# Halving the last block's context pieces between the tiles' finishing steps, centring the last tile on VectorE, and moving up the first slot's root and low part

## The chip, the cores and the metric

The kernel runs on one core of one Trainium2 chip. The metric is device time in microseconds (us) of one execution; three runs of the kernel before are at hand. One more execution was profiled, and every row below is from it. Engines: PE is TensorE, DVE is VectorE, ACT is ScalarE, POOL is GpSimd, SP is SyncE, which here only issues DMAs.

## What is computed

Two decoder layers, each a gated cross-attention replacement and a gated feed-forward part, on 2048 tokens of width 512. Cut to what matters:

```
x = x + tanh(g_xattn[0]) * experts(layernorm(x), token_ids, ctx)     # 4 experts, each token goes to one
x = x + tanh(g_ffn[0])   * rmsnorm(fp4_ffn(layernorm(x)))            # weights dequantised from 4 bits
x = x + tanh(g_xattn[1]) * fp8_matmul(layernorm(x), ctx)             # ctx and input rounded to fp8
x = x + tanh(g_ffn[1])   * ternary_ffn(layernorm(x))                 # weights in {-1, 0, 1}, activations int8

def _fp8_quant_dequant(x):
    amax = jnp.max(jnp.abs(x))
    scale = FP8_E4M3_MAX / jnp.maximum(amax, EPS)
    q = jnp.clip(x * scale, -FP8_E4M3_MAX, FP8_E4M3_MAX).astype(jnp.float8_e4m3fn)
    return q.astype(jnp.float32) / scale
```

The fp8 rounding needs the largest entry of its whole input, so the third line can only begin when the largest entry of all 16 token tiles after the second line is known.

## The kernel before

The program is three blocks one after the other, with a barrier of all engines between them. Each engine has its own list of instructions, written out by hand, and runs it in order; engines wait for each other by semaphores.

**Stage 1** (`stage1`, the experts) sorts the tokens by expert and works on 19 slots of 128 tokens. GpSimd gathers each slot's rows with an indirect DMA (`gather`, L309), four ahead (`RING`). For a slot, VectorE takes mean and variance (`statistics`, L571 and L576), GpSimd makes a first guess of the inverse root by a power (L339 and L341), VectorE refines it and writes the normalised rows (`normalise`, L616 to L626), ScalarE takes the high half of each number (`high_part`, L365), VectorE the rest (`low_part`, L594), PE transposes both (L458), ScalarE copies the result out of PSUM (`evacuate_x`, L377), and PE multiplies with the expert (`product`, L447 to L449). Ahead of that the four expert matrices are split into a high half (ScalarE, L358) and a low half (`split_context`, VectorE, L563); the first product waits for all four. Beside the slots runs a chain that expands the 4-bit weights of stage 2 in 19 chunks: SP loads packed words (L260), VectorE shifts and masks them (`shift_and_mask`, L602 and L604), ScalarE writes the weights (`words_to_weights`, L404). SP starts the first of these loads when the fourth gather has landed:

```
        sp.wait_ge(gathered[RING - 1], 16)
        sp.dma_start(scale_in[:], gu_scales).then_inc(scales_in, 16)
        for c in range(RING):
            load_words(c)
```

On ScalarE the first chunk's `words_to_weights` stands ahead of the first slot's `gate` and of the second slot's `evacuate_x`, for which PE's second product waits.

**Stage 2** (`stage2`, the 4-bit feed-forward) works on 4 blocks of 4 token tiles. In a block, PE runs 11 hidden groups `f` (gate and up products in four parts `k`, L1097 and L1098), with rescaling between the parts by ScalarE (L991, L996) and VectorE (`scale_both`, L1226). VectorE's `hidden` (L1234) writes the group's product, GpSimd's `hidden` (L909, L911) splits it into two halves for PE. Then PE runs the down product of each tile (`down`, L1138 to L1140, 33 matmuls). For each tile ScalarE takes the sum of squares (`square`, L1028), VectorE `mean_square` (L1312), GpSimd a power (`rms`, L915), VectorE `finish` (L1318 to L1328: coefficient, new rows, mean and variance), GpSimd `centre` (L921), VectorE `reach` (L1332, the largest centred entry). The down products of a block's third and fourth tile wait for the `finish` of its first and second. After a block GpSimd's `deviations` (`pool_rsqrt`, L700, eight small instructions) makes the inverse roots of its four tiles.

Between these steps the matrix `ctx` is rounded to fp8 in 8 pieces (`context`): four VectorE instructions into the one pair of buffers `scaled`, `magic` (L1302, L1304, L1306, L1308), then one on GpSimd (L932). A piece's first instruction waits until GpSimd is done with the piece before it (`piece_quantised`). Which piece goes where is a table by block: those in the first list stand in the loop over `f`, after the group that `QUANTISE_AT` names; those in the second list after the loop.

```
QUANTISED = (((), ()), ((), (0,)), ((), (1,)), ((2,), (3, 4, 5, 6, 7)))
QUANTISE_AT = ((), (), (), (8,))
```

In the last block, piece 2 is in the loop, and pieces 3, 4 and 5 stand ahead of the `mean_square` of tiles 12, 13 and 14, pieces 6 and 7 ahead of that of tile 15. **Stages 3 and 4** (`stages34`) begin with the largest entry over all tiles (L1824 on), and the tensor engine's work there waits for it.

Of the kernel before, what the change touches and what calls it, by code (L numbers as in the profile page):

```python
# [26 lines left out]
NT = TOK // P  # L27
# [35 lines left out]
BT = 4  # L63
BLOCKS = NT // BT
# [14 lines left out]
QUANTISED = (((), ()), ((), (0,)), ((), (1,)), ((2,), (3, 4, 5, 6, 7)))  # L79
QUANTISE_AT = ((), (), (), (8,))  # L80
RING = 4
# [33 lines left out]
def stage1(core, scope, x, tok, ctx_t, packed, scales, gu_scales, g_xattn, g_ffn, rows):  # L115
# [167 lines left out]
    def _(pool):  # L283
# [34 lines left out]

        pool.wait_ge(sorted_, 1)
        for s in range(RING):  # L320
            gather(s)
# [8 lines left out]
        for i in STEPS:  # L330
            if (c := chunk_of(i, 0)) is not None and WORDS[c][0] >= GU:
                if (s := slot_of(i, 2)) is not None:
                    pool.wait_ge(xn_done, s + 1)
                low_words(c)
            if (s := slot_of(i, 3)) is not None:
                pool.wait_ge(var_done, s + 1)
                if s > 0:
                    pool.wait_ge(rs_done, s)
                pool.tensor_tensor(var_eps[:], mean_var[:, 1:2], core.const[:, 0:1], ALU.add).then_inc(guess_step, 1)  # L339
                pool.wait_ge(guess_step, 2 * s + 1)  # L340
                pool.tensor_tensor(rs_guess[:], var_eps[:], core.neg_half[:, 0:1], ALU.pow).then_inc(guess_step, 1)  # L341
            if (s := slot_of(i, 6)) is not None and s >= RING:
                gather(s)
            if (s := slot_of(i, -3)) is not None:
                scatter(s)
# [149 lines left out]
    def _(dve):  # L495
# [151 lines left out]
        normalise(0)  # L647
        split_context(3)
        low_part(0)
# [53 lines left out]
def stage2(core, scope, x, rows, staged):  # L703
# [179 lines left out]
    def _(pool):  # L883
# [61 lines left out]
        for b in range(BLOCKS):  # L945
            last = b == BLOCKS - 1
            if b > 0:
                rms(BT * b - 1)
                centre(BT * b - 1)
            for f in range(F2):  # L950
                if not last and f == BT + 2:
                    guess(b + 2)
                hidden(b, f)
                if b > 0 and f == 1:
                    deviations(b - 1)
                if f in QUANTISE_AT[b]:
                    context(QUANTISED[b][0][QUANTISE_AT[b].index(f)])
            if not last:
                low(b, 0)
                low(b, 1)  # L960
            for t in range(BT - 1):
                rms(BT * b + t)
                centre(BT * b + t)
                if not last and t < 2:
                    low(b, t + 2)
                for p in QUANTISED[b][1][t:t + 1]:
                    context(p)
        for p in QUANTISED[BLOCKS - 1][1][BT - 1:]:
            context(p)
        rms(NT - 1)  # L970
        centre(NT - 1)
# [215 lines left out]
    def _(dve):  # L1187
# [108 lines left out]
        def context(p):  # L1296
# [7 lines left out]
            dve.tensor_scalar(magic.bitcast(I32), scaled.bitcast(I32), EXPONENT, None, ALU.bitwise_and).then_inc(quant, 1)  # L1304
            dve.wait_ge(quant, 3 * p + 1)
            dve.tensor_scalar(magic, magic, FP8_LEAST, FP8_MAGIC, ALU.max, ALU.mult).then_inc(quant, 1)  # L1306
            dve.wait_ge(quant, 3 * p + 2)
            dve.scalar_tensor_tensor(scaled, scaled, -FP8_MAX, magic, ALU.max, ALU.add).then_inc(quant, 1)  # L1308

# [42 lines left out]
        for b in range(BLOCKS):  # L1352
            last = b == BLOCKS - 1
            for f, k in parts(b):
# [21 lines left out]
                if f in QUANTISE_AT[b]:  # L1376
                    context(QUANTISED[b][0][QUANTISE_AT[b].index(f)])
# [6 lines left out]
            if last:  # L1384
                for t in range(BT):
                    for p in QUANTISED[b][1][t:t + 1 + t // (BT - 1)]:
                        context(p)
                    mean_square(BT * b + t)
                    finish(BT * b + t)
                    reach(BT * b + t)  # L1390
                continue
# [674 lines left out]
```

## Time and profile before

| what | us |
|---|---|
| three runs: lowest, median, highest | 779.67, 779.89, 780.15 |
| the profiled execution's own time | 781.48 |
| its span, first to last instruction | 779.7 |
| busy in the span: PE, DVE, ACT, POOL | 651.8, 594.9, 481.7, 422.5 |
| last block's down products on PE end | 503.49 |
| stage 2's last instruction (POOL) ends | 530.96 |
| stage 3's first instruction (DVE) begins | 531.97 |
| granted TensorE clock, mean | 0.941 |

A time in a row of the trace counts from the span's start. A row of the timeline has the start, the duration, engine, line, operation, what it writes and reads, and in brackets how long the engine sat idle before it and which instruction ended that. Where an engine is busy half of the time in a stretch in which the others are idle too, the time there is a chain that goes from one engine to the other and back, and what counts is the length of the chain, not the busy time of either.

### The profile page before, as it was taken

Reading aid. Unit: us, or ns where it says so; the run is one execution under the profiler, and the core shown is the slowest. Engines: PE = TensorE matmul, PEld = TensorE weight load, DVE = VectorE, ACT = ScalarE, POOL = GpSimd, SP = SyncE. Lnnn points to the kernel's source line nnn. Section 1 sums busy time; section 2 is a strip of 40 time slices with the busy share of each in tenths; the row PEclk is TensorE's granted clock in tenths of the full one; section 3 lists DMA queues with packets and bytes.
Section 4 is the critical chain, followed back from the end, with each engine's and each line's share of the span. In section 5 each row is a group of like instructions: output and inputs, shape, how many; then the busy total and the mean of one; then the engine's idle time right before and its main releaser. Section 6 shows DMA issues by size and latency. Waiting matters only on the chain. (4 is left out here: it accounts for less than half of the span.)

```text
span 779.7 us, 11572 instructions
## 1 busy us (share of the span) xinstructions
PE 651.8 (84%) x3397; PEld 302.0 (39%) x3443; DVE 594.9 (76%) x1049; ACT 481.7 (62%) x728; POOL 422.5 (54%) x518
## 2 busy tenths in 40 slices
PE   1699999837998899889989898804799999999997
PEld 0255555413343344333434343302344444444443
DVE  7788888426785777787877777654799999999874
ACT  5388877506965587547743582102578787887863
POOL 3455576334543366545635475444367767677640
PEclk9799999968999999899989899956999999999999
DMA  6466973149755501541152020001000000000001
GB/s 243 122 192 184 279 215 100 59 88 276 196 167 167 208 1 55 189 162 54 55 187 84 28 82 27 1 0 54 0 14 15 27 14 13 27 13 27 14 15 41
DMA packets 23654, 72.05 MB, mean 92 GB/s; under 512 B 3000, under 2 KB 4024, under 8 KB 22968
## 3 DMA queue, kind: packets, MB, share of 16 engines
q1 hardware_dynamic: 18136, 56.27, 22.7%
q0 software_dynamic: 5472, 15.21, 7.4%
q8 instruction: 24, 0.39, 0.2%
q14 instruction: 22, 0.18, 0.1%
HBM read 62.29 MB, written 9.18 MB: 92 GB/s over the span
## 5 line engine op out<-in xcount | busy, mean ns | idle before, releaser
L1097 PE MATMUL s_ps_gu<-s_xt,gu 128*128 128x512 f16 x352 | 137.6, 391 | 14.4 <-DVE s_ps_gu L1226 13.0
L1098 PE MATMUL s_ps_gu<-s_xt,gu 128*128 128x512 f16 x352 | 136.8, 389 | 0.0
L991 ACT ACTIVATE s_ps_gu<-s_ps_gu,gu_ratio 128x512 f32<-128x512 f32 x88 | 58.2, 661 | 31.3 <-PE s_ps_gu L1098 31.3
L1226 DVE TENSOR_TENSOR s_ps_gu<-s_ps_gu,gu_ratio 128x1024 f32<-128x1024 f32 x44 | 54.1, 1231 | 29.8 <-PE s_ps_gu L1098 29.8
L1139 PE MATMUL s_ps_gu<-down_lo,s_hh 128*128 128x512 bf16 x173 | 68.6, 396 | 0.4
L909 POOL CAST s_hh<-s_h 128x512 bf16<-128x512 f32 x44 | 39.0, 885 | 54.1 <-DVE s_h L1234 53.9
L1140 PE MATMUL s_ps_gu<-down_hi,s_hl 128*128 128x512 bf16 x172 | 68.0, 396 | 0.2
L1138 PE MATMUL s_ps_gu<-down_hi,s_hh 128*128 128x512 bf16 x168 | 66.8, 398 | 0.9 <-POOL s_hl L911 0.7
L1740 PE MATMUL s_ps_g<-tern,s_xqt 128*128 128x512 fp8e4 x256 | 66.5, 383 | 1.0 <-ACT s_xqt L1656 0.9
L1740 PE MATMUL s_ps_u<-tern,s_xqt 128*128 128x512 fp8e4 x256 | 66.6, 383 | 0.0
L1097 PEld LDWEIGHTS s_ps_gu<-s_xt,gu 128*128 128x128 bf16 x352 | 34.9, 99 | 80.0 <-DVE s_ps_gu L1226 18.2
L996 ACT ACTIVATE s_ps_gu<-s_ps_gu,gu_ratio 128x512 f32<-128x512 f32 x88 | 58.1, 661 | 0.6 <-PE s_ps_gu L1098 0.6
L1785 PE MATMUL s_ps<-tern,s_hqt 128*128 128x512 fp8e4 x256 | 57.9, 379 | 0.7 <-issue 0.7
L911 POOL TENSOR_TENSOR s_hl<-s_h,s_hh 128x512 f16<-128x512 f32 x44 | 51.7, 1175 | 3.5
L1849 DVE SCALAR_TENSOR_TENSOR s_h<-s_ps_u,s_up_scale,s_sg 128x512 f32<-128x512 f32 x64 | 47.9, 749 | 7.2 <-PE s_ps_u L1740 2.5
L921 POOL TENSOR_SCALAR s_centred<-resid,x_mean_var 128x512 f32<-128x512 f32 x16 | 27.2, 1700 | 40.5 <-DVE x_mean_var L1328 40.5
L1098 PEld LDWEIGHTS s_ps_gu<-s_xt,gu 128*128 128x128 bf16 x352 | 35.1, 100 | 32.8 <-issue 3.0
L1617 ACT ACTIVATE s_sg<-s_ps_g,s_gate_scale 128x512 f32<-128x512 f32 x64 | 43.4, 678 | 4.0 <-PE s_ps_g L1740 3.1
L1977 DVE TENSOR_SCALAR s_hq<-s_h,s_h_abs 128x1024 f32<-128x1024 f32 x32 | 42.6, 1370 | 1.5
L1234 DVE SCALAR_TENSOR_TENSOR s_h<-s_ps_gu,gu_ratio,s_sg 128x512 f32<-128x512 f32 x44 | 32.9, 747 | 12.1 <-ACT s_sg L1004 11.2
L1004 ACT ACTIVATE s_sg<-s_ps_gu,gu_ratio 128x512 f32<-128x512 f32 x44 | 30.3, 688 | 15.6 <-PE s_ps_gu L1098 15.1
L1854 DVE TENSOR_REDUCE s_h_abs<-s_h 128x1 f32<-128x1024 f32 x32 | 38.9, 1215 | 0.6
(281 smaller groups left out, 1584.4 us busy)
## 6 DMA issues: line engine op xcount, KB each, us to landing
stage<-staged SPq DMA_DIRECT2D x52, 512.0 KB, 3.8
s_last_slot<-staged SPq DMA_DIRECT2D x12, 512.0 KB, 4.1
tern<-packed SPq DMA_DIRECT2D x11, 512.0 KB
stage<-ctx_t SPq DMA_DIRECT2D x4, 1024.0 KB, 9.9
out<-resid SPq DMA_DIRECT2D x16, 256.0 KB, 2.0
resid<-x SPq DMA_DIRECT2D x3, 1024.0 KB, 12.6
resid<-rows_after_experts POOLq DMA_DIRECT2D x3, 1024.0 KB, 13.8
tern<-packed SPq DMA_DIRECT2D x8, 352.0 KB
```

The lines of the kernel that those rows point to most:

```text
L911: pool.tensor_tensor(hl[:, f, :], h[:, n % HRING, :], hh[:, f, :], ALU.subtract).then_inc(hl_done, 1)
L991: act.activation(ps_g[:, f % BANKS, :], ps_g[:, f % BANKS, :], ACT.Copy, scale=core.gu_ratio[:, f, k:k + 1])\
L996: act.activation(ps_u[:, f % BANKS, :], ps_u[:, f % BANKS, :], ACT.Copy, scale=core.gu_ratio[:, F2 + f, k:k + 1])\
L1097: pe.matmul(bank, core.gu[:, cols], x_hi, start=(k == 0), stop=False, skip_group_check=True)
L1098: return pe.matmul(bank, core.gu[:, cols], x_lo, start=False, stop=True, skip_group_check=True)
L1138: pe.matmul(ps_y[t % 2], h_hi, core.down_hi[:, cols], start=(f == 0), stop=False)
L1139: pe.matmul(ps_y[t % 2], h_hi, core.down_lo[:, cols], start=False, stop=False)
L1140: mm = pe.matmul(ps_y[t % 2], h_lo, core.down_hi[:, cols], start=False, stop=(f == F2 - 1))
L1226: dve.tensor_tensor(ps_gu[:, f % BANKS], ps_gu[:, f % BANKS], ratio, ALU.mult).then_inc(scaled_by_dve, 1)
L1740: mm = pe.matmul(bank[c % 2][:], xqt[:, k, :], core.tern[:, matrix, k * I4 + c * D:k * I4 + (c + 1) * D], start=(k == 0), stop=(k == KT - 1))
L1785: mm = pe.matmul(ps_4[:], hqt[:, i // 8, (i % 8) * P:(i % 8 + 1) * P], core.tern[:, 2, i * D:(i + 1) * D], start=(i == 0), stop=(i == I4 / ...
L1849: dve.scalar_tensor_tensor(h[:, c, :], ps_u[c % 2][:], up_scale[:], sg[:, c % 2, :], ALU.mult, ALU.mult).then_inc(h_done, 1)
```

## The change

It has four parts. (1) In stage 1 the first slot's power on GpSimd (`guess`) is moved from behind the fourth gather to behind the second; the lines L339 and L341 are L323 and L325 now. (2) In stage 1 VectorE's `low_part(0)` is moved from behind the fourth `split_context` to directly behind `normalise(0)`. (3) In stage 2 `context` is cut into `context_exponent` (first two VectorE instructions) and `context_magic` (last two). In the last block pieces 2 and 3 stand in the loop, their halves behind groups 7 and 8, 9 and 10; piece 4 is whole behind the loop; of pieces 5, 6 and 7 the second half stands between `mean_square` and `finish` of tiles 12, 13 and 14, and the first half of the next one between `finish` and `reach`. GpSimd's part of each follows its `rms` and goes ahead of its `centre`. (4) The last tile is centred by VectorE. PE, ScalarE and SP keep their order. Cut to the core:

```diff
-QUANTISED = (((), ()), ((), (0,)), ((), (1,)), ((2,), (3, 4, 5, 6, 7)))
-QUANTISE_AT = ((), (), (), (8,))
+QUANTISED = (((), ()), ((), (0,)), ((), (1,)), ((2, 3), (4, 5, 6, 7)))
+EXPONENT_AT = ((), (), (), (7, 9))
...
         pool.wait_ge(sorted_, 1)
-        for s in range(RING):
-            gather(s)
+        gather(0)
+        gather(1)
+        guess(0)
+        gather(2)
+        gather(3)
...
         normalise(0)
+        low_part(0)
         split_context(3)
-        low_part(0)
...
-                if f in QUANTISE_AT[b]:
-                    context(QUANTISED[b][0][QUANTISE_AT[b].index(f)])
+                if f - 1 in EXPONENT_AT[b]:
+                    context(QUANTISED[b][0][EXPONENT_AT[b].index(f - 1)])
...
+            if last:
+                context(QUANTISED[b][1][0])
             for t in range(BT - 1):
                 rms(BT * b + t)
+                if last:
+                    context(QUANTISED[b][1][t + 1])
                 centre(BT * b + t)
...
         rms(NT - 1)
-        centre(NT - 1)
         deviations(BLOCKS - 1)
...
-                if f in QUANTISE_AT[b]:
-                    context(QUANTISED[b][0][QUANTISE_AT[b].index(f)])
+                if f in EXPONENT_AT[b]:
+                    context_exponent(QUANTISED[b][0][EXPONENT_AT[b].index(f)])
+                if f - 1 in EXPONENT_AT[b]:
+                    context_magic(QUANTISED[b][0][EXPONENT_AT[b].index(f - 1)])
...
             if last:
-                for t in range(BT):
-                    for p in QUANTISED[b][1][t:t + 1 + t // (BT - 1)]:
-                        context(p)
+                between = QUANTISED[b][1][1:]
+                context(QUANTISED[b][1][0])
+                context_exponent(between[0])
+                for t in range(BT - 1):
                     mean_square(BT * b + t)
+                    context_magic(between[t])
                     finish(BT * b + t)
+                    if t + 1 < len(between):
+                        context_exponent(between[t + 1])
                     reach(BT * b + t)
+                mean_square(NT - 1)
+                finish(NT - 1)
+                dve.wait_ge(out_var_done, NT)
+                dve.wait_ge(reach_done, NT - 1)
+                dve.tensor_scalar(centred[:], core.resid[:, NT - 1, :], core.x2_mean_var[:, NT - 1, 0:1], None, ALU.subtract)\
+                    .then_inc(centred_done, 1)
+                reach(NT - 1)
                 continue
```

GpSimd at the start of stage 1 (`resid<-x,gather_i` is a gather, `var_eps` and `rs_guess` the two instructions of the power), before:

```order
L309 DMA resid<-x,gather_i 128x512 [waits sorted]
L309 DMA resid<-x,gather_i 128x512 x3
L339 TENSOR_TENSOR var_eps<-mean_var,const 128x1 [waits var_done]
L341 TENSOR_TENSOR rs_guess<-var_eps,neg_half 128x1 [waits guess_step]
L339 TENSOR_TENSOR var_eps<-mean_var,const 128x1 [waits rs_done,var_done]
```

and now:

```order
L309 DMA resid<-x,gather_i 128x512 [waits sorted]
L309 DMA resid<-x,gather_i 128x512
L323 TENSOR_TENSOR var_eps<-mean_var,const 128x1 [waits var_done]
L325 TENSOR_TENSOR rs_guess<-var_eps,neg_half 128x1 [waits guess_step]
L309 DMA resid<-x,gather_i 128x512 x2
```

The third and fourth gather now stand behind the power, and so behind the wait for the first slot's variance.

VectorE in one tile of the last block, from its mean square to the next tile's (`s_single` are columns of one small tile: sums, guesses, coefficients), before:

```order
L1312 TENSOR_SCALAR s_single<-s_single 128x1 [waits s2_sumsq_done]
L1318 SCALAR_TENSOR_TENSOR s_single<-s_single 128x1 [waits s2_rms_guessed]
L1320 TENSOR_SCALAR s_single<-s_single 128x1 [waits s2_rms_step]
L1322 SCALAR_TENSOR_TENSOR s_single<-s_single,gates 128x1 [waits s2_rms_step]
L1324 SCALAR_TENSOR_TENSOR resid<-s_ps_gu,s_single,resid 128x512 [waits s2_coef_done]
L1326 BN_STATS s_out_stats<-resid 128x6 [waits s2_x2_done]
L1328 BN_AGGR x_mean_var<-s_out_stats 128x2 [waits s2_out_stats_done]
L1332 TENSOR_REDUCE x_reach<-s_centred 128x1 [waits s2_centred_done]
L1302 TENSOR_SCALAR s_scaled_magic<-stage,c_scale 128x1024 [waits s2_piece_quantised,s2_limit_done,s2_staged_in0]
L1304 TENSOR_SCALAR s_scaled_magic<-s_scaled_magic 128x1024 [waits s2_piece_left]
L1306 TENSOR_SCALAR s_scaled_magic<-s_scaled_magic 128x1024 [waits s2_quant]
L1308 SCALAR_TENSOR_TENSOR s_scaled_magic<-s_scaled_magic 128x1024 [waits s2_quant]
```

and now:

```order
L1328 TENSOR_SCALAR s_single<-s_single 128x1 [waits s2_sumsq_done]
L1318 TENSOR_SCALAR s_scaled_magic<-s_scaled_magic 128x1024 [waits s2_quant]
L1320 SCALAR_TENSOR_TENSOR s_scaled_magic<-s_scaled_magic 128x1024 [waits s2_quant]
L1334 SCALAR_TENSOR_TENSOR s_single<-s_single 128x1 [waits s2_rms_guessed]
L1336 TENSOR_SCALAR s_single<-s_single 128x1 [waits s2_rms_step]
L1338 SCALAR_TENSOR_TENSOR s_single<-s_single,gates 128x1 [waits s2_rms_step]
L1340 SCALAR_TENSOR_TENSOR resid<-s_ps_gu,s_single,resid 128x512 [waits s2_coef_done]
L1342 BN_STATS s_out_stats<-resid 128x6 [waits s2_x2_done]
L1344 BN_AGGR x_mean_var<-s_out_stats 128x2 [waits s2_out_stats_done]
L1311 TENSOR_SCALAR s_scaled_magic<-stage,c_scale 128x1024 [waits s2_piece_quantised,s2_limit_done,s2_staged_in2]
L1313 TENSOR_SCALAR s_scaled_magic<-s_scaled_magic 128x1024 [waits s2_piece_left]
L1348 TENSOR_REDUCE x_reach<-s_centred 128x1 [waits s2_centred_done]
```

The piece's second half (L1318, L1320 of the changed file) lies between the mean square and the finish, the next piece's first half (L1311, L1313) between the finish and the reach.

GpSimd behind the last block's loop (`stage<-s_scaled_magic` is a piece, `s_centred` the centring), before:

```order
L915 TENSOR_TENSOR s_single<-s_single,neg_half 128x1 [waits s2_ms_done]
L921 TENSOR_SCALAR s_centred<-resid,x_mean_var 128x512 [waits s2_reach_done,s2_out_var_done]
L932 TENSOR_TENSOR stage<-s_scaled_magic 128x1024 [waits s2_quant]
L915 TENSOR_TENSOR s_single<-s_single,neg_half 128x1 [waits s2_ms_done]
L921 TENSOR_SCALAR s_centred<-resid,x_mean_var 128x512 [waits s2_reach_done,s2_out_var_done]
```

and now:

```order
L939 TENSOR_TENSOR stage<-s_scaled_magic 128x1024 [waits s2_quant] x2
L922 TENSOR_TENSOR s_single<-s_single,neg_half 128x1 [waits s2_ms_done]
L939 TENSOR_TENSOR stage<-s_scaled_magic 128x1024 [waits s2_quant]
L928 TENSOR_SCALAR s_centred<-resid,x_mean_var 128x512 [waits s2_reach_done,s2_out_var_done]
L922 TENSOR_TENSOR s_single<-s_single,neg_half 128x1 [waits s2_ms_done]
```

Pieces 3 and 4 stand ahead of the first tile's power, and each later piece between a tile's power and its centring.

## Rows read from the trace of the kernel before

**Rows 1.** Busy time by stretch, last block's tail (us and count each; then clock, DMA):

```profile
478.47:503.49 25.02, 24.91 (x114) 10.99 (x113) 16.15 (x29) 2.06 (x6) 11.43 (x8) 1.00 0.00 1
503.49:531.97 28.48, 0.00 (x0) 0.00 (x0) 13.68 (x25) 0.69 (x2) 13.42 (x14) 0.58 0.00 0
```

**Rows 2.** Groups by line, 478.47 to 531.97: count | busy, mean ns | idle before:

```profile
L932 POOL TENSOR_TENSOR stage<-s_scaled_magic 128x1024 bf16<-128x1024 f32 x5 | 11.7, 2346 | 7.4 <-DVE s_scaled_magic L1308 7.4
L1308 DVE SCALAR_TENSOR_TENSOR s_scaled_magic<-s_scaled_magic 128x1024 f32<-128x1024 f32 x5 | 6.1, 1225 | 0.2
...
L1302 DVE TENSOR_SCALAR s_scaled_magic<-stage,c_scale 128x1024 f32<-128x1024 f32 x4 | 3.0, 753 | 7.8 <-POOL stage L932 7.8
```

**Rows 3.** Timeline of VectorE in the tail (start, duration):

```profile
482.97 0.15 DVE L1312 TENSOR_SCALAR s_single<-s_single 128x1 f32<-128x1 f32 x1
...
493.68 0.15 DVE L1312 TENSOR_SCALAR s_single<-s_single 128x1 f32<-128x1 f32 x1
494.51 0.22 DVE L1318 SCALAR_TENSOR_TENSOR s_single<-s_single 128x1 f32<-128x1 f32 x1 [0.68 <-POOL s_single L915]
...
498.60 0.69 DVE L1332 TENSOR_REDUCE x_reach<-s_centred 128x1 f32<-128x512 f32 x1 [1.70 <-POOL s_centred L921]
...
521.15 0.15 DVE L1312 TENSOR_SCALAR s_single<-s_single 128x1 f32<-128x1 f32 x1
...
526.43 0.18 DVE L1328 BATCH_NORM_AGGREGATE x_mean_var<-s_out_stats 128x2 f32<-128x6 f32 x1
```

**Rows 4.** Timeline of GpSimd at the end of stage 2:

```profile
526.72 1.57 POOL L921 TENSOR_SCALAR s_centred<-resid,x_mean_var 128x512 f32<-128x512 f32 x1 [2.53 <-DVE x_mean_var L1328]
...
530.76 0.20 POOL L700 TENSOR_TENSOR x_rs<-s_x_work,s_x_guess 128x4 f32<-128x4 f32 x1
```

**Rows 5.** Timeline of PE in the last block's loop:

```profile
474.22 0.39 PE L1097 MATMUL s_ps_gu<-s_xt,gu 128*128 128x512 f16 x1 [1.94 <-DVE s_ps_gu L1226]
```

**Rows 6.** Timeline of VectorE, two instructions beside GpSimd's in earlier blocks:

```profile
337.65 1.14 DVE L1259 TENSOR_SCALAR s_below<-stage,s_w_half 128x1024 bf16<-128x1024 f32 x1
...
412.48 3.19 DVE L1266 SCALAR_TENSOR_TENSOR tern<-stage,s_w_half,s_below 128x1024 fp8e4<-128x1024 f32 x1
```

**Rows 7.** Timeline of GpSimd at the same places:

```profile
337.28 1.98 POOL L921 TENSOR_SCALAR s_centred<-resid,x_mean_var 128x512 f32<-128x512 f32 x1 [2.53 <-DVE x_mean_var L1328]
...
411.78 2.80 POOL L932 TENSOR_TENSOR stage<-s_scaled_magic 128x1024 bf16<-128x1024 f32 x1
```

**Rows 8.** One line of stage 4 (durations ns: least, median, most):

```profile
L1968 DVE TENSOR_TENSOR s_h_abs<-s_h_abs x16: 158/924/1107, 565.6 to 767.8; 128x1 f32<-128x1 f32 x16
```

**Rows 9.** Timeline of VectorE at the start of stage 1:

```profile
18.85 2.26 DVE L563 SCALAR_TENSOR_TENSOR c_lo<-stage,c_hi 128x2048 f16<-128x2048 f32 x1
22.84 0.22 DVE L616 SCALAR_TENSOR_TENSOR newton<-rs_guess,var_eps 128x1 f32<-128x1 f32 x1 [1.73 <-POOL rs_guess L341]
...
32.39 0.75 DVE L602 TENSOR_SCALAR tern<-tern,shift 128x1024 int32<-128x1024 int32 x1 [0.97 <-DMA tern<-packed]
```

**Rows 10.** Timeline of GpSimd at the start of stage 1:

```profile
19.24 2.69 POOL L309 DMA_INDIRECT resid<-x,gather_i  x1 [0.30 <-issue]
21.96 0.20 POOL L339 TENSOR_TENSOR var_eps<-mean_var,const 128x1 f32<-128x1 f32 x1
...
28.73 1.01 POOL L309 DMA_INDIRECT resid<-x,gather_i  x1 [0.18 <-issue]
30.87 0.60 POOL L339 TENSOR_TENSOR var_eps<-mean_var,const 128x1 f32<-128x1 f32 x1 [1.13 <-DVE mean_var L576]
```

**Rows 11.** Timeline of SP's queue, its first DMA behind the fourth gather:

```profile
24.95 0.33 SPq L266 DMA_DIRECT2D scale_in<-gu_scales  x1
```

**Rows 12.** Timeline of ScalarE, first chunk of weights:

```profile
33.90 1.06 ACT L404 ACTIVATE gu<-tern 128x1024 bf16<-128x1024 f16 x1 [3.28 <-DVE tern L604]
```

**Rows 13.** Timeline of PE, in the first product and at the second's start:

```profile
29.62 0.63 PE L448 MATMUL ps_z<-c_lo,xt 128*128 x1
...
36.50 0.39 PE L447 MATMUL ps_z<-c_hi,xt 128*128 x1 [2.04 <-ACT xt L377]
```

More of the change, by code:

```diff
@@ L317, in scatter, with guess @@
                 .then_inc(scattered[s % XOUTS], 16)
-        pool.wait_ge(sorted_, 1)
-        for s in range(RING):
-            gather(s)
+        def guess(s):
+            pool.wait_ge(var_done, s + 1)
+            if s > 0:
+                pool.wait_ge(rs_done, s)
+            pool.tensor_tensor(var_eps[:], mean_var[:, 1:2], core.const[:, 0:1], ALU.add).then_inc(guess_step, 1)
+            pool.wait_ge(guess_step, 2 * s + 1)
+            pool.tensor_tensor(rs_guess[:], var_eps[:], core.neg_half[:, 0:1], ALU.pow).then_inc(guess_step, 1)
+        pool.wait_ge(sorted_, 1)
+        gather(0)
[3 more added lines that the diff above has]
+        gather(3)
         def low_words(c):
@@ L335, in _ @@
             if (s := slot_of(i, 3)) is not None:
-                pool.wait_ge(var_done, s + 1)
                 if s > 0:
[L338 to L341, printed above, removed]
+                    guess(s)
             if (s := slot_of(i, 6)) is not None and s >= RING:
@@ L965, in _ @@
                     low(b, t + 2)
-                for p in QUANTISED[b][1][t:t + 1]:
-                    context(p)
-        for p in QUANTISED[BLOCKS - 1][1][BT - 1:]:
-            context(p)
+                if not last:
+                    for p in QUANTISED[b][1][t:t + 1]:
+                        context(p)
         rms(NT - 1)
-        centre(NT - 1)
         deviations(BLOCKS - 1)
@@ L1294, in context_scale, with context_exponent @@
             dve.tensor_scalar(core.c_scale[:], core.c_max[:, 0:1], FP8_MAX, None, ALU.mult).then_inc(limit_done, 1)
-        def context(p):
+        def context_exponent(p):
             piece = landed(dve, ("quantise", CONTEXT, p))
@@ L1304, in context, with context_magic @@
             dve.tensor_scalar(magic.bitcast(I32), scaled.bitcast(I32), EXPONENT, None, ALU.bitwise_and).then_inc(quant, 1)
+        def context_magic(p):
             dve.wait_ge(quant, 3 * p + 1)
@@ L1308, in context @@
             dve.scalar_tensor_tensor(scaled, scaled, -FP8_MAX, magic, ALU.max, ALU.add).then_inc(quant, 1)
+        def context(p):
+            context_exponent(p)
+            context_magic(p)
         def mean_square(n):
@@ L1384, in _ @@
             if last:
-                for t in range(BT):
-                    for p in QUANTISED[b][1][t:t + 1 + t // (BT - 1)]:
-                        context(p)
+                between = QUANTISED[b][1][1:]
+                context(QUANTISED[b][1][0])
+                context_exponent(between[0])
+                for t in range(BT - 1):
                     mean_square(BT * b + t)
+                    context_magic(between[t])
                     finish(BT * b + t)
+                    if t + 1 < len(between):
+                        context_exponent(between[t + 1])
                     reach(BT * b + t)
+                mean_square(NT - 1)
[5 more added lines that the diff above has]
+                reach(NT - 1)
                 continue
```

## The prediction

> **What bounds the kernel now.** I read the busy time by stretch first, then the groups by line of the stretch that looks empty, then its timelines. The reader is to see that the last block ends in a hole: from 503.49 to 531.97 PE does nothing, and VectorE and GpSimd are each busy for under half of the time [rows 1]. The groups say why: GpSimd's step of a piece (2.35 us) waits for VectorE's L1308, and VectorE's next piece waits for GpSimd's step [rows 2]. It is one chain that goes back and forth. A tile's turn in it is the 10.71 us between two mean squares, 482.97 and 493.68 [rows 3]. It consists of mean square, root and finish (to 496.90, which is 498.60 less the wait of 1.70: 3.22 us, of it 2.39 from L1318 on), centring and reach (to 499.3: 2.4), the wait for GpSimd's piece (1.7) and the next piece's four instructions (3.4: L1302 0.75, L1308 1.23 [rows 2], so 0.7 for each of the two between). The last tile's mean square stands at 521.15 and its variance is ready at 526.61 [rows 3]; centring and eight small GpSimd instructions end stage 2 at 530.96 [rows 4]. All of it is on the path, since stage 3 waits for the barrier.
>
> At the other end of the program I read the timelines of all engines up to 40 us. There VectorE waits 0.97 us for packed words [rows 9], ScalarE for VectorE's mask [rows 12], and PE's second product for ScalarE's copy behind it [rows 13]. SP starts those loads only when the fourth gather has landed, at 24.95 [rows 11].
>
> **What holds what.** The change puts GpSimd's and VectorE's steps side by side, so it matters whether they run side by side. They often don't. L1266, of the kind and size of L1308 (1.23), takes 3.19 us and ends 1.1 after GpSimd's piece, which ran from 411.78 to 414.58 [rows 2, 6, 7]. A VectorE instruction on one number per partition has a median of 924 ns, with 158 where GpSimd is idle [rows 8]. In the other direction, GpSimd's L339 takes 0.60 where it meets VectorE's low part, which has two inputs in SBUF, and 0.20 alone [rows 10], and the fourth gather 2.69, until 0.82 after the third split's end (18.85 + 2.26 = 21.11), against 1.01 [rows 9, 10]. So I take it that a VectorE instruction with two SBUF inputs and a GpSimd instruction that reads SBUF exclude each other. L1318 and L1322 of the finish are such instructions.
>
> **Tail, first part: the loop.** The halves fit between the groups better than a whole piece, and the 1.94 us for which PE waited for `scale_both` [rows 5] go. But piece 3 is paid in the loop too. GpSimd does piece 2 behind group 8, until about 474.1; the first half of piece 3, held by GpSimd's two instructions of group 9, ends near 476.8, group 10's `hidden` near 477.4, the second half near 479.6, GpSimd's group 10 at 480.6 and its piece 3 at 483.0. So PE's first down product ends only some 0.6 us earlier. Then piece 4 stands whole: 3.4 + 0.1 on VectorE (486.5), 2.35 + 0.1 on GpSimd (489.0), then the first half of piece 5, 1.5: the first mean square comes at **490.5** instead of 482.97, 7.5 us later.
>
> **Tail, second part: a tile's turn.** From a mean square: 0.1, then the second half, 0.7 + 1.23, with the root on GpSimd hidden beside it: 2.05. Now GpSimd has its piece step and VectorE the finish, and both start at once. L1318 gets in first; L1322 then waits until the step ends, some 2.2 later, and 1.95 of finish are left: 4.15 in all, instead of 2.39. Behind it centring and the next first half meet. The nearest row is GpSimd's centring beside two VectorE instructions of the same kind: 1.98 instead of 1.57, the second of the two taking 1.14, where L1302 of its kind takes 0.75 [rows 2, 4, 6, 7]. So 0.1 + 1.98 + 0.7 for the reach = 2.75. A turn is 2.05 + 4.15 + 2.75 = **8.95** us. Tiles 13 and 14 come at 499.5 and 508.4; tile 14 has no first half behind it (8.6), so tile 15's mean square stands at 517.0 (521.15 before).
>
> **Tail, third part: the last tile.** No piece stands before it: 3.22 to its variance, 520.3 (526.61 before; 2.9 of its 5.46 was the root behind GpSimd's piece 7). VectorE centres it, and GpSimd goes straight to the eight small instructions, 2.7 (530.96 less the centring's end at 528.29), held some 0.5 by VectorE's centring at the start: 523.6. **The tail gains 530.96 − 523.6 = 7.4 us.** Bounds: with nothing held, the first mean square is at 488.5 and the turn 6.7 (2.05, GpSimd's 2.35, centring and reach), so the end 514.5, a gain of 16.4; with the root also held behind the second half (0.5 a tile, of the 0.83 from mean square to L1318 [rows 3]) and the first half waiting out the centring (0.85, two tiles), a gain of 4.2. I take 7.4, since the rows on small and large instructions both show the hold. PE's down products of tiles 14 and 15 now wait for the finish of tiles 12 and 13 (495.8 and 504.8); at 7.2 us each (33 at 0.218: 24.91 over 114 [rows 1]) they end at 503.0 and 512.0, before the mean squares that need them.
>
> **Head.** GpSimd now turns to the root at about 19, when the variance is there, instead of 21.96 [rows 10], but the third split holds it until 21.11 [rows 9]; so it is done at 21.8 and VectorE goes on 1.0 us earlier (it waited 1.73). With the low part in front of the fourth split, PE transposes slot 0 some 2.4 us earlier and begins the first product 2.4 earlier. None of it reaches the path, because the second product waits for the words. And these are later: gathers 2 and 3 start at 22.0 and 23.3, and the fourth ends at 24.3 (1.01 each, 0.3 between) instead of 21.93; SP goes on at 27.3, and words, VectorE's mask, ScalarE and PE's second product follow, 2.3 later. PE stands idle longer before it; after its idle time in this place matmuls take 0.63 instead of 0.39 [rows 13], the lower of its two levels (1.2 GHz), and I add 0.6. **The head loses 2.9 us**, and nothing gives it back, since PE is then full for the rest of the stage. Bounds: 1.0 if the root isn't held (gather 3 ends at 23.2), 6.4 if the fourth gather is caught behind the fourth split (ends at 27.4).
>
> **Sum.** −7.4 + 2.9 = −4.5. The profiled execution's own time is 781.48, so 777.0; the median of the runs is 1.6 lower, so **775.4**.
>
> **Rivals.**
> (1) The finish isn't held by GpSimd's piece (its instructions are small, and no row shows L1318 or L1322 beside a step of GpSimd). Then a turn is 1.75 shorter, three times: 770.2. Against it: rows 8. Chance 0.12.
> (2) The first half's second instruction waits out the whole centring: 0.85 in two turns, 777.1. Against it: the 1.14 of rows 6, beside a centring of 1.98. Chance 0.12. The Trainium skill's page "SBUF — State Buffer", section "Who interferes with whom", states it so: the ports that VectorE and GpSimd share are held for the whole instruction, and the other one fully blocks. By that rule the sum would be −2.8 instead of −4.5; the row speaks for less.
> (3) The fourth gather is caught behind the fourth split, 3.1 later still: 778.5, hardly a change. For it: the gather of rows 10 that was caught; against it: VectorE stands idle when this one starts. Chance 0.08.
> (4) Slower: PE's clock. PE is new in standing idle for 7 us, between the down products of tiles 13 and 14. If it then runs both remaining products at the lower level, at 0.43 a matmul, they take 14.2 each: the product of tile 14 ends at 510.0, that of tile 15 at 524.2, and the last mean square comes at 525.1 instead of 517.0. The tail then loses 0.6, and the time is 783.4. It decides from the point where the two products together take over 4.9 us longer than I take. For it: the 0.63 of rows 13; against it: that stretch had pauses between the products, this has none. Chance 0.06.
>
> **How the numbers follow.** The forecast has 0.62; its own range, with the bounds of head and tail, is 771.5 to 778.5. About 0.2% (1.6 us) is what a measurement can tell. Nearly all of the forecast, rival 1 and most of rival 2 are faster by more than that, rival 3 lies about at the edge, rival 4 is slower: faster 0.80, within 0.2% 0.13, slower 0.07. The range of 8 in 10 goes from 768.5 (rival 1 with the smaller loss at the head) to 779.0.
>
> **What would show it.** In the profile of the changed kernel: L1338 (the old L1322) takes about 2 us in tiles 12 to 14 and 0.22 in tile 15 (else rival 1); mean squares 9 us apart; L1313 about 1.1 between finish and reach (else rival 2); stage 2's last instruction 7 us nearer to the loop's end; SP's first load near 27.3 and PE's second product near 39. The prediction is wrong if the words land no later, if a turn is not between 8 and 10 us, or if PE's last product ends behind the mean square that waits for it.

## The result

The changed kernel takes 775.54 us (median of 5 runs, 773.65 to 776.04), the kernel before 780.15 (5 runs, 779.67 to 781.08). The ratio is 0.9936, with a 95% interval from 0.9921 to 0.9951: faster by 0.64%, 5.0 us (3.8 to 6.2). The profiled execution is the one of 775.54, its span 773.8.

### The tail, after

First the busy time of the stretches that answer to [rows 1] (us and count of PE, PE's loads, VectorE, ScalarE and GpSimd; then granted clock and DMA):

```profile
481.60:498.19 16.59, 8.03 (x37) 3.45 (x37) 10.27 (x15) 1.38 (x4) 9.35 (x5) 0.90 0.00 0
498.19:514.50 16.31, 16.31 (x66) 6.74 (x66) 14.90 (x23) 0.69 (x2) 9.91 (x6) 0.89 0.00 1
514.50:526.53 12.03, 0.04 (x1) 0.00 (x0) 6.75 (x14) 0.69 (x2) 5.33 (x10) 0.68 0.00 0
```

PE's hole at the end is 12 us long instead of 28. Over half of PE's work there (66 of the 114 matmuls of [rows 1]) has moved behind a new hole: the last two down products now wait for the tiles. PE, the first matmul behind the hole and the first at the upper clock again:

```profile
498.19 0.61 PE L1147 MATMUL s_ps_gu<-down_hi,s_hh 128*128 128x512 bf16 x1 [7.21 <-DVE resid L1340]
...
501.94 0.38 PE L1147 MATMUL s_ps_gu<-down_hi,s_hh 128*128 128x512 bf16 x1
```

VectorE is busy for 14.90 of the 16.31 us beside these products, but the timeline tells what it is busy with. VectorE, tile 12 and the first instruction of tile 13, then the last tile:

```profile
492.85 0.15 DVE L1328 TENSOR_SCALAR s_single<-s_single 128x1 f32<-128x1 f32 x1
492.96 0.69 DVE L1318 TENSOR_SCALAR s_scaled_magic<-s_scaled_magic 128x1024 f32<-128x1024 f32 x1
493.69 1.22 DVE L1320 SCALAR_TENSOR_TENSOR s_scaled_magic<-s_scaled_magic 128x1024 f32<-128x1024 f32 x1
494.83 0.21 DVE L1334 SCALAR_TENSOR_TENSOR s_single<-s_single 128x1 f32<-128x1 f32 x1
495.08 0.15 DVE L1336 TENSOR_SCALAR s_single<-s_single 128x1 f32<-128x1 f32 x1
495.27 2.08 DVE L1338 SCALAR_TENSOR_TENSOR s_single<-s_single,gates 128x1 f32<-128x1 f32 x1
...
499.01 0.75 DVE L1311 TENSOR_SCALAR s_scaled_magic<-stage,c_scale 128x1024 f32<-128x1024 f32 x1
499.80 1.06 DVE L1313 TENSOR_SCALAR s_scaled_magic<-s_scaled_magic 128x1024 int32<-128x1024 int32 x1
501.35 0.69 DVE L1348 TENSOR_REDUCE x_reach<-s_centred 128x1 f32<-128x512 f32 x1 [0.50 <-POOL s_centred L928]
501.96 0.14 DVE L1328 TENSOR_SCALAR s_single<-s_single 128x1 f32<-128x1 f32 x1
...
519.49 0.14 DVE L1328 TENSOR_SCALAR s_single<-s_single 128x1 f32<-128x1 f32 x1
...
520.76 0.22 DVE L1338 SCALAR_TENSOR_TENSOR s_single<-s_single,gates 128x1 f32<-128x1 f32 x1
...
522.75 0.52 DVE L1417 TENSOR_SCALAR s_centred<-resid,x_mean_var 128x512 f32<-128x512 f32 x1
```

L1338 works on one number per partition. It takes 2.08 us in tile 12 (2.09 and 2.08 in tiles 13 and 14) and 0.22 in tile 15, behind which no piece stands. GpSimd's timeline shows what it meets:

```profile
495.00 2.34 POOL L939 TENSOR_TENSOR stage<-s_scaled_magic 128x1024 bf16<-128x1024 f32 x1 [0.94 <-DVE s_scaled_magic L1320]
499.18 2.14 POOL L928 TENSOR_SCALAR s_centred<-resid,x_mean_var 128x512 f32<-128x512 f32 x1 [1.85 <-DVE x_mean_var L1344]
...
522.79 0.20 POOL L707 TENSOR_TENSOR s_x_ve<-x_mean_var,const 128x4 f32<-128x4 f32 x1 [2.51 <-DVE x_mean_var L1344]
...
525.32 0.20 POOL L707 TENSOR_TENSOR x_rs<-s_x_work,s_x_guess 128x4 f32<-128x4 f32 x1
```

L1338 ends at 497.35, GpSimd's piece step at 497.34: it was held to the end of it. A turn is 492.85 to 501.96, 9.11 us (then 9.05 and 8.48), where it was 10.71 [rows 3]. The last GpSimd instruction ends at 525.52 instead of 530.96 [rows 4].

### The head, after

SP's queue, then GpSimd, VectorE, ScalarE and PE:

```profile
27.35 0.33 SPq L266 DMA_DIRECT2D scale_in<-gu_scales  x1
27.73 2.86 SPq L260 DMA_DIRECT2D tern<-packed  x4
```

```profile
19.00 2.14 POOL L323 TENSOR_TENSOR var_eps<-mean_var,const 128x1 f32<-128x1 f32 x1 [2.27 <-DVE mean_var L583]
...
23.28 0.95 POOL L309 DMA_INDIRECT resid<-x,gather_i  x1 [0.30 <-issue]
...
28.73 1.00 POOL L309 DMA_INDIRECT resid<-x,gather_i  x1 [0.18 <-issue]
```

```profile
35.77 0.75 DVE L609 TENSOR_SCALAR tern<-tern,shift 128x1024 int32<-128x1024 int32 x1 [4.34 <-DMA tern<-packed]
```

```profile
37.28 1.06 ACT L411 ACTIVATE gu<-tern 128x1024 bf16<-128x1024 f16 x1 [6.65 <-DVE tern L611]
```

```profile
39.88 0.60 PE L454 MATMUL ps_z<-c_hi,xt 128*128 x1 [7.77 <-ACT xt L384]
```

SP's loads are 2.40 later (24.95 in [rows 11]), VectorE's words, ScalarE's copy and PE's second product 3.38 (32.39, 33.90 and 36.50 in [rows 9, 12, 13]). The third product starts at 46.58 instead of 42.63, 3.95 later.

### Where the time went

Followed along the program, the second kernel is 3.95 later at the third product, 2.51 later at the `hidden` of the last block's group 7 (466.76 against 464.25), 5.44 earlier at the first instruction of stage 3 (526.53 against 531.97) and 5.94 earlier at the end. So the head lost 3.95, 1.44 of it came back ahead of the tail, the tail gained 7.95, and stages 3 and 4 0.5. The runs differ by less than these two executions, 5.0 us (3.8 to 6.2): the kernel before was profiled in an execution 1.3 us above its median.

The 1.44 came back in one place. PE pauses 2.92 us ahead of the last block's group 0 and starts again at 433.55 before and at 437.67 after. The windows around it, of the kernel before:

```profile
432.00:436.00 4.00, 2.45 (x6) 0.89 (x7) 3.17 (x8) 1.19 (x2) 0.57 (x1) 0.59 0.46 133
436.00:440.00 4.00, 4.00 (x12) 1.48 (x11) 2.84 (x5) 1.10 (x3) 1.76 (x2) 0.56 0.01 2
440.00:444.00 4.00, 4.00 (x20) 1.71 (x19) 2.38 (x4) 3.56 (x7) 1.66 (x3) 1.00 0.00 0
```

and of the changed one:

```profile
436.00:440.00 4.00, 2.33 (x6) 0.89 (x7) 3.17 (x8) 1.07 (x2) 0.57 (x1) 0.63 0.42 133
440.00:444.00 4.00, 4.00 (x19) 1.72 (x17) 3.19 (x5) 2.70 (x6) 2.51 (x3) 0.95 0.01 2
```

PE starts again 4.1 us later, and yet the granted clock is back at its upper level at about 440 in both. The matmuls follow each other at 0.43 us, the lower level, from 433.55 to 439.5 in the kernel before and from 437.67 to 440.5 in the changed one: 12 go through in a window of mostly lower clock, 19 or 20 in one of upper. The work on PE is the same, and the experiments show it go either way: behind the same pause of 2.92 us the lower level lasts 5.9 us in `head_as_before` and 2.5 in `words_after_second`. So I don't count it as a saving of the change.

### The profile page after: what moved, and what is told of

It is laid out like the page before. It is cut to its first block and busy times, and to the rows that moved or that the text cites. A ratio compares the mean times of both kernels' runs of the same rounds, so it can differ in the third digit from the quotient of the medians.

```text
span 773.8 us, 11618 instructions
## 1 busy us (share of the span) xinstructions
PE 654.0 (85%) x3443; PEld 301.0 (39%) x3443; DVE 599.8 (78%) x1050; ACT 481.3 (62%) x728; POOL 424.7 (55%) x517
## 5 line engine op out<-in xcount | busy, mean ns | idle before, releaser
L1147 PE MATMUL s_ps_gu<-down_hi,s_hh 128*128 128x512 bf16 x176 | 70.1, 398 | 9.2 <-DVE resid L1340 7.2
L918 POOL TENSOR_TENSOR s_hl<-s_h,s_hh 128x512 f16<-128x512 f32 x44 | 53.4, 1214 | 3.5
```

Source lines behind the costliest of these rows:

```text
L918: pool.tensor_tensor(hl[:, f, :], h[:, n % HRING, :], hh[:, f, :], ALU.subtract).then_inc(hl_done, 1)
L1147: pe.matmul(ps_y[t % 2], h_hi, core.down_hi[:, cols], start=(f == 0), stop=False)
```

## The experiments

Eleven kernels, each in five rounds (4 to 12 runs) beside the kernel before. Ratios are to the kernel before; "from after" is the difference to the changed kernel's 0.9936, in us of the 780.

| kernel | median us | ratio, 95% interval | from after |
|---|---|---|---|
| head_as_before | 772.99 | 0.9895 (0.9876 to 0.9915) | −3.2 |
| head_alone | 785.18 | 1.0048 (1.0034 to 1.0062) | |
| one_input_finish | 771.71 | 0.9879 (0.9861 to 0.9897) | −4.4 |
| last_centre_gpsimd | 777.27 | 0.9960 (0.9946 to 0.9973) | +1.9 |
| low_alone_moved | 772.38 | 0.9905 (0.9890 to 0.9920) | −2.4 |
| root_alone_moved | 777.65 | 0.9969 (0.9958 to 0.9980) | +2.6 |
| words_after_second | 773.05 | 0.9912 (0.9899 to 0.9926) | −1.9 |
| combo | 767.75 | 0.9835 (0.9818 to 0.9851) | −7.9 |
| whole_pieces | 779.39 | 0.9988 (0.9976 to 1.0001) | +4.1 |
| combo_words_third | 765.59 | 0.9807 (0.9791 to 0.9824) | −10.1 |
| fifth_gather_later | 774.90 | 0.9922 (0.9899 to 0.9946) | −1.1 |

### What the head costs

`head_as_before`: the changed kernel with the head of the kernel before.

```diff
-        gather(0)
-        gather(1)
-        guess(0)
-        gather(2)
-        gather(3)
+        for s in range(RING):
+            gather(s)
...
-                if s > 0:
-                    guess(s)
+                guess(s)
...
+        split_context(3)
         low_part(0)
-        split_context(3)
```

> The changed kernel with its head put back: root of slot 0 behind the four gathers, low part behind the fourth split. My theory: the words are loaded only when the fourth gather has landed, and the change made that 2.4 us later and the first load 1.0 longer, so PE's second product started 3.4 later, of which 2.5 was left at the last block. Put back, the second product starts at 36.5 again and the time is 2.5 to 3.4 shorter than the changed kernel's 775.5: 772.1 to 773.0. Rival: the later start is absorbed further on (the 1.4 that came back between 440 and 445 is the rule), then 774.5 to 775.5.

`head_alone` is the opposite, the kernel before with these edits the other way round.

> The kernel before with nothing but the two moves at the head. My theory: slower than before by 2.5 to 3.4 us, 782.6 to 783.5, with the second product near 39.9. Rival (the head's loss is absorbed): 780 to 781. Rival (the low part's move helps when the tail isn't changed): below 780.

Put back, the head gives 3.2 us (0.41% of 780); alone it costs 0.48%, 3.7 us (2.7 to 4.8), with the second product at 39.89. That is at the upper end of the 2.5 to 3.4 us expected, or above it. Both rivals fall: the loss isn't absorbed, and the low part's move doesn't make up for it. The tail without the head is 0.9895, 8.2 us; 8.2 less 3.7 is 4.5, and the two together gave 5.0, well inside the intervals: they add.

Which of the two moves costs it? `low_alone_moved` undoes the first two pieces of the diff above, `root_alone_moved` the third.

> The changed kernel with the root of slot 0 behind the four gathers again; the low part stays ahead of the fourth split. My theory: the head's loss is the two gathers behind the root and nothing else, so the words land as early as before (SP near 25.0, PE's second product near 36.6) and the time is that of the changed kernel with its whole head put back, 771.5 to 773.5. Rival: the low part ahead of the split costs something by itself, 774 or above.

> The changed kernel with the low part behind the fourth split again; the root of slot 0 stays between the gathers. My theory: it keeps the whole loss, SP near 27.3, second product near 39.9, 775 to 776. Rival: the low part's move is what costs, 772 to 773.

The root's move costs it. With the low part moved alone the second product starts at 36.41 and the time is that of `head_as_before` (0.9905 and 0.9895 overlap). But the low part isn't idle: without it the root's move is worse than in the changed kernel, 0.9969, which I hadn't expected (775 to 776; 777.65 came). GpSimd in `root_alone_moved`, the third and fourth gather:

```profile
21.99 1.00 POOL L309 DMA_INDIRECT resid<-x,gather_i  x1 [0.18 <-issue]
23.30 2.94 POOL L309 DMA_INDIRECT resid<-x,gather_i  x1 [0.30 <-issue]
```

and VectorE beside it:

```profile
23.14 2.27 DVE L570 SCALAR_TENSOR_TENSOR c_lo<-stage,c_hi 128x2048 f16<-128x2048 f32 x1
```

This is the prediction's rival 3 in the flesh. The fourth split starts 0.16 us ahead of the fourth gather, ends at 25.41, and the gather ends 0.83 behind it, at 26.24; SP goes on at 29.28, and the second product starts at 41.29, 1.41 later than in the changed kernel. The rest of the 2.6 us I haven't traced. In the changed kernel VectorE waits 0.70 for ScalarE's copy ahead of the low part, the split starts at 24.51 only, and the gather is through at 24.23. The move that I costed at nothing keeps the gather clear by 0.28 us.

### Why the words were 1.0 us later still

The first words took 8.04 us from SP's issue to VectorE (27.73 to 35.77), against 7.07 before (25.32 to 32.39). The fifth gather, at 28.73 in both, now comes 1.0 behind that issue instead of 3.4. The 8.04 is one draw: the five profiles with this whole head have 7.35 to 8.44 (7.9 on average), three with the old one 7.07 to 7.54 (7.3), so some 0.6 of the 1.0 comes again. `fifth_gather_later`:

```diff
-            if (s := slot_of(i, 6)) is not None and s >= RING:
+            if (s := slot_of(i, 6)) is not None and s > RING:
+                if s == RING + 1:
+                    gather(RING)
                 gather(s)
```

> The changed kernel with its fifth gather, which GpSimd issued at 28.73, 1.0 us behind SP's first load of words, issued behind the next slot's root instead, near 32. My theory: that gather's rows share the DMA engines with the first words and make their landing 7.9 us long on average (8.0, 7.8, 7.9, 8.4, 7.4 in the five profiles with the changed head) instead of 7.3 (7.1, 7.3, 7.5 with the old one, where the gather comes 3.4 behind). Then VectorE takes the words 7.0 to 7.4 after SP's issue, near 34.9, and the time falls by 0.5 to 1: 774.5 to 775. Rival: the load is longer for another reason, 7.9 again and 775.5; or the fifth gather, landing near 42, makes slot 4 late, 776 or above.

The gather goes out at 32.07, and the words come 6.23 us after SP's issue at 27.60:

```profile
33.83 0.75 DVE L611 TENSOR_SCALAR tern<-tern,shift 128x1024 int32<-128x1024 int32 x1 [2.60 <-DMA tern<-packed]
```

The 6.23 is below all eight of these, and the landing gets shorter as the gather comes later (1.0, 3.4 and 4.5 us behind the issue), so I take the gather for the cause, though on one profile. The second product starts at 37.94, 1.94 earlier. The time says little, as the interval holds 0.9936. The profiled execution is 2.15 us ahead of the changed kernel's at 320, 1.06 at 440 (VectorE's `scale_both` there) and not ahead at 445, the place where the changed kernel got 1.44 back. Here the lower level lasted from 436.3 to 442.2, as long as in the kernel before:

```profile
436.00:440.00 4.00, 3.74 (x9) 1.34 (x10) 2.52 (x9) 1.32 (x2) 1.13 (x2) 0.50 0.43 131
440.00:444.00 4.00, 4.00 (x15) 1.61 (x14) 2.53 (x3) 2.26 (x4) 2.41 (x3) 0.72 0.00 2
```

### Must the words wait for the gathers?

`words_after_second`:

```diff
-        sp.wait_ge(gathered[RING - 1], 16)
+        sp.wait_ge(gathered[1], 16)
```

> The changed kernel, but SP waits for the second gather (landed at 19.2) instead of the fourth (27.3) before it loads the words. My theory: the words' landing sets the second product, so the words are there near 27, VectorE's mask follows its low part of slot 1 at 31.4 without a wait, and the second product starts near 35.2 instead of 39.9: 4.7 earlier, 770 to 772. Rival: the words and gathers 2 and 3 share the DMA engines, slots 2 and 3 come later by what the words gain, and the time stays within 1 us of 775.5.

Between the two. SP loads at 19.64, and the words cost VectorE no wait; but the third gather, issued at 21.99, lands at 32.58 instead of 25.41, and VectorE's statistics of slot 2 now wait 2.62 us for it. The second product starts at 38.12, 1.76 earlier, not 4.7.

### What holds the finish

`one_input_finish`:

```diff
-            dve.scalar_tensor_tensor(rms_work, rms_guess, ms, rms_guess, ALU.mult, ALU.mult).then_inc(rms_step, 1)
+            dve.tensor_scalar(rms_work, rms_guess, ms, rms_guess, ALU.mult, ALU.mult).then_inc(rms_step, 1)
...
-            dve.scalar_tensor_tensor(coef, rms_work, core.gates[:, 2:3], rms_guess, ALU.mult, ALU.mult).then_inc(coef_done, 1)
+            dve.tensor_scalar(coef, rms_work, core.gates[:, 2:3], rms_guess, ALU.mult, ALU.mult).then_inc(coef_done, 1)
```

> The changed kernel; in the finish of a tile the two instructions that read two tensors in SBUF (guess and guess, work and guess) read one tensor and two per-partition scalars instead, same values. My theory: two tensor inputs in SBUF are what GpSimd's piece step excludes; then L1338 takes 0.15 to 0.25 us in tiles 12 to 14 instead of 2.08, a turn 7.2 to 7.5 instead of 9.05, and the time falls by about 5: 770 to 771. Rival 1: L1340, with one input in PSUM and one in SBUF, is held instead: a turn of 8.6 or more, 774 or above. Rival 2: what holds is the reading of SBUF as such, however many inputs: no change, 775.5.

VectorE in tile 12, up to tile 13's mean square:

```profile
493.01 0.15 DVE L1328 TENSOR_SCALAR s_single<-s_single 128x1 f32<-128x1 f32 x1
...
495.00 0.27 DVE L1334 TENSOR_SCALAR s_single<-s_single 128x1 f32<-128x1 f32 x1
495.30 0.15 DVE L1336 TENSOR_SCALAR s_single<-s_single 128x1 f32<-128x1 f32 x1
495.49 0.27 DVE L1338 TENSOR_SCALAR s_single<-s_single,gates 128x1 f32<-128x1 f32 x1
495.80 0.75 DVE L1340 SCALAR_TENSOR_TENSOR resid<-s_ps_gu,s_single,resid 128x512 f32<-128x512 f32 x1
...
497.65 1.18 DVE L1311 TENSOR_SCALAR s_scaled_magic<-stage,c_scale 128x1024 f32<-128x1024 f32 x1
498.86 0.97 DVE L1313 TENSOR_SCALAR s_scaled_magic<-s_scaled_magic 128x1024 int32<-128x1024 int32 x1
499.76 0.67 DVE L1348 TENSOR_REDUCE x_reach<-s_centred 128x1 f32<-128x512 f32 x1
500.35 0.14 DVE L1328 TENSOR_SCALAR s_single<-s_single 128x1 f32<-128x1 f32 x1
```

and GpSimd beside it:

```profile
495.17 2.35 POOL L939 TENSOR_TENSOR stage<-s_scaled_magic 128x1024 bf16<-128x1024 f32 x1 [0.95 <-DVE s_scaled_magic L1320]
497.60 1.69 POOL L928 TENSOR_SCALAR s_centred<-resid,x_mean_var 128x512 f32<-128x512 f32 x1
```

The same product of the same numbers takes 0.27 us beside GpSimd's step instead of 2.08, and the step takes its 2.35 as before. Both rivals fall: L1340, with one input in PSUM and one in SBUF, takes 0.75 beside the step, and these instructions with one tensor in SBUF go through. L1340 is of the operation that was held in L1338, so it isn't the operation that holds but the second tensor in SBUF. A turn is 7.34 us (then 7.26 and 6.72), and the time falls by 4.4, a little less than the 5 expected. Stage 3 starts 5.03 us earlier than in the changed kernel, and of that 3.4 are left at the end: in stage 3, at 531.5 to 536.5, the clock is 0.79 where it is 0.89 in the changed kernel, though PE started there 5 us earlier. Whether that is the whole of the 1.6 isn't shown. The Trainium skill's page "SBUF — State Buffer", section "Who interferes with whom", says that a VectorE instruction with two SBUF inputs contends with a GpSimd instruction that reads SBUF, and one with at most one such input, outside the modes that use both ports, does not. By that rule, the trace agrees: 2.08 and 0.27.

### What the parts of the tail are worth

`whole_pieces` (GpSimd's order goes back with it):

```diff
-                context_exponent(between[0])
...
+                    context(QUANTISED[b][1][t + 1])
                     mean_square(BT * b + t)
-                    context_magic(between[t])
                     finish(BT * b + t)
-                    if t + 1 < len(between):
-                        context_exponent(between[t + 1])
```

> The changed kernel with pieces 5 to 7 whole again between the reach of one tile and the mean square of the next, GpSimd's piece step behind its centring, as in the kernel before; pieces 2 to 4, the last centring and the head stay changed. My theory: the halves carry the gain of the tail. Then the first mean square comes near 495.0 (piece 4's step on GpSimd ends at 491.4, and piece 5 takes 3.5), a turn is 10.7 again, the last tile's mean square stands near 522 and its root behind piece 7, so stage 2 ends near 529.7 instead of 525.5: 779 to 780.5. Rival: the gain comes from the one piece less behind the loop and from VectorE's centring, and the halves, with GpSimd's hold on the finish, give nothing: 775 to 777.

The halves, with GpSimd's order that goes with them, carry half of the tail's 8.2: 779.39, 4.1 us back. The first mean square stands at 494.53, the turns are 10.70 and 10.72, and VectorE waits again:

```profile
501.84 0.75 DVE L1311 TENSOR_SCALAR s_scaled_magic<-stage,c_scale 128x1024 f32<-128x1024 f32 x1 [1.73 <-POOL stage L939]
...
523.71 0.22 DVE L1334 SCALAR_TENSOR_TENSOR s_single<-s_single 128x1 f32<-128x1 f32 x1 [2.09 <-POOL s_single L922]
```

`last_centre_gpsimd`:

```diff
         rms(NT - 1)
+        centre(NT - 1)
         deviations(BLOCKS - 1)
...
-                dve.wait_ge(out_var_done, NT)
-                dve.wait_ge(reach_done, NT - 1)
-                dve.tensor_scalar(centred[:], core.resid[:, NT - 1, :], core.x2_mean_var[:, NT - 1, 0:1], None, ALU.subtract)\
-                    .then_inc(centred_done, 1)
```

> The changed kernel with the last tile centred by GpSimd again, as before. My theory: GpSimd's centring takes 1.57 us and the eight small instructions start that much later, while VectorE's centring (0.52) didn't hold them: slower by 1.6 to 1.7 us, 777.1 to 777.2. Rival: VectorE's centring did cost something that I don't see in their durations, or stage 3 starts on something else: 775.5 to 776.3.

As expected, 777.27: VectorE's centring of the last tile is worth 1.7 us by the medians (1.9 by the ratios). With the halves' 4.1 that leaves some 2.2 of the 8.2 for pieces 2 and 3 in the loop, which no run changes by themselves.

### A faster kernel

`combo` joins `head_as_before` and `one_input_finish`; `combo_words_third` also lets SP wait for the third gather instead of the fourth.

> The changed kernel with its head put back and with the finish on one tensor input. The head gave 3.2 by the ratios (0.9936 against 0.9895) and the one-input finish 4.5 (0.9879); they lie at opposite ends of the program and should add: ratio 0.984, some 767.5 to 768.5. Rival: the clock or stage 3 takes a part back, 769 to 771.

> The kernel with the head put back and the finish on one tensor input, and SP waits for the third gather (landed at 21.4) instead of the fourth (24.8). My theory: VectorE waits 1.34 us for the words there, and no more than that can be gained, since its own queue sets the start then: ratio 0.982 to 0.983, some 1 us better than 0.9835. Rival: the fourth gather, now beside the words, lands later than the statistics of slot 3 want it (near 36), and nothing is gained or 1 us lost: 0.9835 to 0.985.

The two add: 767.75. With the words behind the third gather 765.59, ratio 0.9807, 14.9 us under the kernel before and 10 under the changed one. VectorE's wait of 1.34 us for the words is gone, and the fourth gather still lands at 24.76 (24.83): its instruction on GpSimd starts at 19.24, ahead of the words, which go out at 21.70. The last step gave 2.2 us where I had set 1.3 as its limit; the second product is only 0.43 earlier and the third 1.36. In the profiled executions the lead grows to 1.99 at stage 2's first `hidden` and 2.4 at its last, which I haven't traced, and the intervals of the two kernels overlap, so I don't claim it.

## Why the prediction was right, and where it wasn't

The forecast was 775.4 and 775.54 came. The main paths were right, two terms were mis-sized, and that the sum came so close is luck. Its steps, one by one:

- **The loop.** First mean square 7.5 later, at 490.5 on the old scale: 492.85 less the 2.51 by which the loop was late is 490.34. The wait of 1.94 us [rows 5] went, and piece 3 took its time: its first half waited 1.67 for GpSimd's piece 2, and PE waits 1.35 at 483.04 for GpSimd's half of the last group.
- **A turn.** Forecast 8.95, measured 9.11 and 9.05; its parts too: second half and root 1.98 to L1334, finish held by 1.86 (2.08 less 0.22), L1313 at 1.06 for 1.1, centring at 2.14 for 1.98. Rival 1 fell with the 2.08. Rival 2 fell with the 1.06: L1313 ended at 500.86, 0.46 ahead of the centring, so the full block that the prediction cites with that rival didn't show there.
- **The last tile.** 519.49 to 522.71, 3.22 as forecast. **One term missed**: I had GpSimd's eight small instructions "held some 0.5 by VectorE's centring at the start". They weren't (the first takes 0.20 beside L1417), and the end came 2.81 after the variance, not 3.3. One tensor input can't be the whole reason, for L1311 has one too, and the centring beside it came late (see the last section); why L1417 holds nothing stays open.
- **PE's clock, rival 4.** The new pause came, 7.21 us, and its first product did start at the lower level (0.61 a matmul at 498.19). But at 501.94 the matmuls are at 0.38 again, and both products end at 514.5, 5 us ahead of the mean square that needs them.
- **The tail's sum** was 7.4; 7.95 by the trace, 8.2 by `head_as_before`.
- **The head.** The path was the right one: root held until 21.14, gathers at 21.97 and 23.28, SP at 27.35 for 27.3. The size was off: 3.38 at the second product instead of 2.3, then 0.57 for the clock (second to third product 6.70 instead of 6.13) for 0.6. The step that failed is "words, VectorE's mask, ScalarE and PE's second product follow, 2.3 later": it took the load's 7.0 us as fixed, and with the fifth gather close behind the load took 8.0 (7.35 to 8.44 in five profiles; 6.2 with the gather further behind). By whole runs the head costs 3.2 to 3.7, in an interval (2.7 to 4.8) that holds the 2.9 too.
- **The low part** was costed as a gain that doesn't reach the path. It keeps the fourth gather off the fourth split, and without it the change is 2.6 us slower.
- **"Nothing gives it back"** failed in the profiled execution, where 1.44 came back by the clock at 440. The runs say that this isn't the head's: with and without the tail's change the head costs its 3 to 4 us.

- **Its additions.** Some don't come out of their own terms. The last tile's give 523.4, not 523.6 (517.0 + 3.22 + 2.67 + 0.5), so the tail's terms make 7.6. A gather that ends at 23.2 is 1.3 late, not 1.0, and rival 3's 3.1 makes the head's loss 6.0, not 6.4. In rival 4 the last mean square comes 0.9 behind the product (524.2 and 525.1), so the two products have 4.1 us to spare, not 4.9. The range of 771.5 to 778.5 isn't what the bounds add up to. None of it changes which rival the rows speak for.

So the sum came out closer than its terms. By the trace the tail's gain was sized 0.55 too small and the head's loss 1.05 too small, and the two cancel in part; the clock's 1.44 and the 0.5 of stages 3 and 4 weren't forecast at all. Between the two profiled executions −4.5 was forecast and −5.94 came; what closes the gap is the 1.6 us by which the profiled execution of the kernel before lay above its runs. By whole runs neither term is shown to differ from its forecast: the tail's interval is 6.6 to 9.7, the head's 2.7 to 4.8.

## What to carry to other kernels

Where two engines hand work to and fro, cut the work into halves that fit behind each other's steps; it gave 4.1 us here. Then look for what the new neighbours do to each other: the instruction that lost 1.86 us a turn works on one number per partition, and writing it with one tensor input instead of two gave as much again as the halves did (4.4 and 4.1 us). And when an instruction is moved up on a queue that also issues DMAs, follow every DMA behind it to whoever waits: a root that VectorE had waited 1.73 us for cost 3 to 4 us in front of two gathers.

## What I had not expected of the hardware

- A hold ends with the holder, small as the held instruction is: L1338, 0.22 us alone, ended within 0.01 us of the end of a step of 2.34, in all three tiles.
- Beside VectorE instructions with one tensor input the two directions differ. GpSimd's centring ended 1.56 us behind the end of L1311 in tiles 12 and 13 (499.76 to 501.32 and 508.81 to 510.37), and alone it takes 1.57: it reads as if it waited L1311 out. L1313 beside the centring took 1.06 (0.69 alone) and ended 0.46 ahead of it: slowed, but not held to its end.
- Some tenths of a us decide: a gather issued 0.16 us behind the start of a split took 2.94 us, and one that ended 0.28 ahead of it took 0.95.
- A gather of GpSimd 1.0 us behind the load of the first words goes with a landing of 7.35 to 8.44 us in five profiles; 4.5 us behind, with 6.2 in one.
- Behind the same pause of PE at the last block's group 0 the lower level lasted 6.0 us in the kernel before, 2.8 in the changed one and 5.9 in `fifth_gather_later`, with the same work on PE. Three us at the lower level are 1.5 us of time, so one profiled execution can mislead by that much; the runs of one kernel here span 1.3 to 5.0 us.
